# Small products moved from one PSUM bank into the score banks, row sums a slot later, half of the value gathers on GpSimd

## The diff under test

The mean, the variance, the transposed values and the projection go into the score bank that is written second in a step; that bank alternates from step to step. The scores of that half wait for the drain. Row sums, normalisation and projection take one slot more. ScalarE gathers value windows 1 and 3, GpSimd 0 and 2. The transposed values lose their bias, which moves through the output weights into the output bias, and are copied by ScalarE and not by VectorE. The query parts get a second buffer, and the orders of the DMA issues and of VectorE's small work change.

```diff
-TAPS_AT = [2, 2, 2, 1, 1, 1, 0]
-TURNED = (TURN + LEAD) % NWIN
+TAPS_AT = [(0, 1), (0, 1), (0, 1), (1, 1), (0, 1), (1, 1), (1, 0)]
+V_ACT = [1, 3]
+V_POOL = [0, 2]
...
-        Pq = sb("Pq", [128, 3, ROW], BF16)
+        Pq = [sb(f"Pq{b}", [128, 3, ROW], BF16) for b in range(2)]
...
+        side = [ps[:, b, 0:ROW] for b in range(2)]
...
# GpSimd
+                for k in V_POOL:
+                    half = slice(PX * (k % 2), PX * (k % 2) + PX)
+                    nc.gpsimd.tensor_copy(Vsel[par][half, w, k // 2], Vpx[b][half, bass.ds(win[k], 1)])\
+                        .then_inc(v_pooled, 1)
...
# ScalarE
+            def keep_vt(t, sub, bank):
...
+                nc.scalar.activation(Vt[:, :, w0 * HEADS:(w0 + nw) * HEADS, 0:HD],
+                                     ps[0:PX, bank, 0:nw * 128].rearrange("q (m w e) -> q m w e", m=2, e=HD),
+                                     ACT.Copy).then_inc(vt_sb, 1)
...
-                for k in range(TOPK):
+                for k in V_ACT:
...
# VectorE, a step
+                    if w == 0 and fresh:
+                        centre(t, side[n % 2])
+                    if w == 2 and g >= 2:
+                        add(d if u > 1 else d - 1, (u - 2) % UNITS, g - 2, n % 2)
                     if w == TURN and not (last and u == UNITS - 1):
-                        copy_max(g + 1)
+                        copy_max(g + 1, n % 2)
...
                     if more:
-                        row_max(n, au, aw, halves(aw)[0])
+                        row_max(n, au, aw, 1 - n % 2)
...
+                    if w == 1 and g >= 2:
+                        normalise(g - 2, u % 2)
...
+                    if more:
+                        row_max(n, au, aw, n % 2)
...
# TensorE, a step
+                    turned, bank = None, n % 2
                     scores_t(g, u, w)
+                    if w == 0 and fresh:
+                        mean(t, side[bank], max_done, place(held, bank))
+                        turned = (cen_ready, t + 1)
+                    if w == 1 and behind:
+                        values_t(lag, 0, bank, max_done, place(held, bank))
+                        turned = (vt_sb, lag * 2 + 1)
+                    if w == 2 and g >= 2:
+                        project(g - 2, (u - 2) % UNITS, bank, max_done, place(held, bank))
+                        turned = (proj_added, g - 1)
+                    if w == 3 and fresh:
+                        variance(t, side[bank], max_done, place(held, bank))
+                        turned = (std_ready, t + 1)
                     if w == TURN and not (last and u == UNITS - 1):
-                        transpose_max(g + 1, held, (aw - 1) % NWIN if more else LAST)
+                        transpose_max(g + 1, held, bank)
+                        turned = (mt_copied, g + 2)
+                    if w == 5 and behind:
+                        values_t(lag, 1, bank, max_done, place(held, bank))
+                        turned = (vt_sb, lag * 2 + 2)
...
                     if more:
-                        scores(n, halves(aw)[0])
+                        scores(n, 1 - bank)
                     if w > 0:
                         weighted(g, u, w - 1)
...
+                    if w == 1 and behind:
+                        keys(lag, *empty)
+                        empty = (k_res, lag + 1)
                     if w == 3 and behind:
-                        values_t(lag, 1, *empty)
-                        empty = (vt_sb, lag * 2 + 2)
+                        values(lag, *empty)
+                        empty = (vs_ready, lag + 1)
...
                     if w == 6 and fresh:
                         queries(t, *empty)
+                    if more:
+                        if turned is not None:
+                            hold(pe, "pe", *turned)
+                        scores(n, bank)
```

More of the change, by code:

```diff
@@ L197, in attention @@
         vt_sb = sem("vt_sb")
-        q_stored = sem("q_stored")
+        q_stored = [sem(f"q_stored{b}") for b in range(2)]
         k_stored = [sem(f"k_stored{b}") for b in range(2)]
@@ L263, in bodies, with place @@
                 body(d, d == 0, d == duos - 1)
[L265 to L271, removed]
+        def place(n, half):
+            return n * 2 + (half == n % 2) + 1
         def late(d, u, first):
@@ L419, in _ @@
             store_idx(0)
-            hold(sp, "sp", q_stored, 6 * 16 * NWIN)
+            for b in range(2):
+                hold(sp, "sp", q_stored[b], K_USES[b] * 96)
             hold(sp, "sp", cleared, 4)
@@ L451, in slot @@
                     load_xp(d, u)
[L452 to L455, removed]
                 if prev:
@@ L460, in slot @@
                 if u == 2:
-                    hold(sp, "sp", v_gathered, d * (UNITS * NWIN * TOPK))
+                    hold(sp, "sp", v_gathered, d * (UNITS * NWIN * len(V_ACT)))
+                    hold(sp, "sp", v_pooled, d * (UNITS * NWIN * len(V_POOL)))
                     store_idx(1)
[L463 to L473, removed]
                 ahead = g + Q_BUFS - 1
-                if g + 1 < duos * UNITS:
-                    lay_max(g + 1)
                 if ahead < duos * UNITS:
-                    hold(sp, "sp", q_stored, (ahead // UNITS + 1) * (6 * 16 * NWIN))
+                    for b in range(2):
+                        hold(sp, "sp", q_stored[b], (ahead // UNITS + 1) * (K_USES[b] * 96))
                     hold(sp, "sp", st_ready, g * NWIN)
@@ L482, in slot @@
                     load_x(e, u + 1)
-                if behind:
+                if u == 0 and not first:
+                    store_u(d - 1, LAST - 2)
+                if before is not None:
+                    store_u(*before)
+                if prev:
+                    rsums_to_dram(g - 1, (u - 1) % 2)
+                if load is not None:
+                    store_x2(*load)
+                if not last and u == 10:
+                    hold(sp, "sp", idx_ready, e * 2 + 2)
+                    store_idx(0)
+                if g + 1 < duos * UNITS:
+                    lay_max(g + 1)
+                if prev:
+                    rsums_spread(g - 1, (u - 1) % 2)
+                if behind:
+                    store_vt(e, u - 1)
+                    store_vs(e, u - 1)
+                if not last and u == LAST:
+                    load_vh(e, 0)
+                if behind:
+                    store_q(e, u - 1)
                     store_k(e, u - 1)
-                if not last and LAST <= u < UNITS - 1:
+                if not last and LAST < u < UNITS - 1:
                     load_vh(e, u - LAST)
@@ L518, in _ @@
             regs = [pool.alloc_register(f"pool_win{k}") for k in range(TOPK)]
+            vregs = [pool.alloc_register(f"pool_vwin{k}") for k in range(TOPK)]
             def square(t, after):
@@ L540, in gather_k, with fetch_v, gather_v @@
                         .then_inc(k_gathered, 1)
+            def fetch_v(u, w):
+                pool.load(vregs, idxrow[0:1, u // NWIN, bass.ds((u % NWIN * NWIN + w) * TOPK, TOPK)])
+            def gather_v(g, u, w):
+                b, par = u // NWIN, u % 2
+                hold(pool, "pool", pv_done, (g - 2) * NWIN + w + 1)
+                win = {k: pool.snap(vregs[k], min_val=0, max_val=WINDOWS - 1) for k in V_POOL}
+                for k in V_POOL:
+                    half = slice(PX * (k % 2), PX * (k % 2) + PX)
+                    nc.gpsimd.tensor_copy(Vsel[par][half, w, k // 2], Vpx[b][half, bass.ds(win[k], 1)])\
+                        .then_inc(v_pooled, 1)
             def split_max(g):
@@ L562, in _ @@
             split_max(0)
+            pool.wait_ge(v_loaded[0], 32 * NWIN)
+            for w in range(NWIN):
+                fetch_v(0, w)
+                gather_v(0, 0, w)
             def slot(d, u, first, last):
@@ L568, in slot @@
                 for w in range(NWIN):
+                    if w == 1 and u <= LAST and not last:
+                        square(e * NWIN + u, e * NWIN - 9 + min(u, 2))
+                    if w == (6 if 1 <= u <= NWIN and not last else 5) and load is not None:
+                        square2(load[0] * NWIN + load[1], e * NWIN + (0 if last else min(u, LAST) + 1))
                     if w == TURN - 1 and not (last and u == UNITS - 1):
                         split_max(g + 1)
+                    if not (last and u == UNITS - 1):
+                        if w == 0 and u + 1 == NWIN:
+                            hold(pool, "pool", v_loaded[1], d * (32 * NWIN) + 32 * NWIN)
+                        if w == 0 and u + 1 == UNITS:
+                            hold(pool, "pool", v_loaded[0], e * (32 * NWIN) + 32 * NWIN)
+                        fetch_v((u + 1) % UNITS, w)
+                        gather_v(g + 1, (u + 1) % UNITS, w)
                     if not (last and u >= UNITS - 2):
@@ L723, in slot @@
                         first_q(lag)
-                    if w == 1 and behind:
+                    if w == 6 and load is not None and not behind:
```

(130 more changed lines are left out.)

167 lines of the change are left out of this document (80 added, 87 removed).

## The computation

```python
xn = ln_c(x)                                   # over the 64 channels
qkv = windows(xn) @ qkv_w + qkv_b              # 49 windows x 64 pixels
logits = q.mean(pixels) * SCALE @ k.mean(pixels).T
r_idx = top_k(logits, 4)                       # 4 windows for each window
attn = softmax((qh * SCALE) @ kh[r_idx].T)     # 8 heads, 256 keys
out = attn @ vh[r_idx]
lepe = conv3x3(v, groups=64)
x = x + (out + lepe) @ wo_w + wo_b
t = tokens(x); t = t + spectral_mixer(ln_t(t)) # not touched
```

## The kernel as it stood

| what | before |
|---|---|
| median of the timed runs | 3680.7 us (3680.46 to 3686.25) |
| the profiled execution, its span | 3674.97 us, 3673.1 us |
| TensorE busy | 2817.6 us (77%) |
| VectorE, ScalarE, GpSimd busy | 61%, 59%, 32% |
| stretch 950 to 1300 us: TensorE, VectorE, ScalarE, GpSimd busy | 293.58, 263.55, 264.92, 158.57 us of 350 |
| stretch 950 to 1300 us: granted clock, DMA share | 0.93, 0.49 |
| row maximum on VectorE (line 896) | 1568 x 681 ns |
| one tap of the convolution on VectorE (line 885) | 448 x 706 ns |
| copy of selected keys on GpSimd (line 539) | 3136 x 333 ns |

### Its profile

The page is one execution under the profiler, slowest core; times in us unless marked ns, Lnnn a source line. Parts: engine busy times, 40 slices in busy tenths (PEclk is TensorE's granted clock), DMA queues, the critical chain, the costliest instruction groups (busy, mean ns, idle before and its releaser), DMA issues. The chain is left out here.

```text
span 3673.1 us, 140543 instructions
## 1 busy us (share of the span) xinstructions
PE 2817.6 (77%) x47950; PEld 1786.4 (49%) x47950; DVE 2251.1 (61%) x3740; ACT 2167.0 (59%) x4972; POOL 1163.7 (32%) x3712
## 2 busy tenths in 40 slices
PE   4515878888888888888888888888878357899955
PEld 1203545554554554555554555545555126777745
DVE  3235678678767866776787687678756253444412
ACT  1103767777787777677777777777878222333300
POOL 1012445445434543444454345344444000000000
PEclk9999998998999899889989989998989676999967
DMA  2342544554455455445545544554422585899889
GB/s 75 104 98 73 142 125 106 137 150 109 112 151 132 107 131 146 107 106 153 135 108 127 140 119 106 142 147 103 100 50 45 74 234 161 171 189 183 179 221 290
DMA packets 829345, 485.53 MB, mean 132 GB/s; under 512 B 571591, under 2 KB 808520, under 8 KB 823528
## 3 DMA queue, kind: packets, MB, share of 16 engines
q1 hardware_dynamic: 766032, 410.50, 45.4%
q10 hardware_dynamic: 62720, 67.46, 7.0%
HBM read 264.57 MB, written 209.19 MB: 129 GB/s over the span
## 5 line engine op out<-in xcount | busy, mean ns | idle before, releaser
L539 POOL COPY Ksel<-Kexp 96x128 int32 x3136 | 915.9, 333 | 1119.7 <-PE ps L1159 1034.5
L896 DVE TENSOR_REDUCE Mx<-ps 128x2 f32<-128x512 f32 x1568 | 1036.3, 681 | 253.9 <-PE ps L1141 247.8
L745 ACT ACTIVATE Pr<-ps 128x1024 f32<-128x1024 f32 x784 | 800.7, 1021 | 498.5 <-PE ps L1159 457.8
L665 ACT ACTIVATE Vsel<-Vpx 64x72 f32 x3136 | 815.5, 260 | 96.1 <-DMA Vpx<-v_dram 25.7
L1141 PE MATMUL ps<-Ksel,Qbd 96*128 96x256 bf16 x3136 | 642.5, 289 | 79.3 <-DVE Mx L896 67.8
L1177 PE MATMUL ps<-Pr,Vsel 128*9 128x64 f32 x25088 | 530.4, 228 | 67.6 <-ACT O L673 35.6
L1159 PEld LDWEIGHTS ps<-Qbd,Ksel 99*128 99x128 bf16 x6272 | 438.3, 102 | 168.3 <-issue 150.8
L1159 PE MATMUL ps<-Qbd,Ksel 99*128 99x128 bf16 x6272 | 510.3, 227 | 3.9 <-DMA Qbd<-MT 3.1
L1177 PEld LDWEIGHTS ps<-Pr,Vsel 128*9 128x9 f32 x25088 | 385.8, 94 | 259.3 <-issue 258.2
L1141 PEld LDWEIGHTS ps<-Ksel,Qbd 96*128 96x128 bf16 x3136 | 209.3, 100 | 380.7 <-issue 302.0
L885 DVE SCALAR_TENSOR_TENSOR XT<-VH,taps,XT 128x448 f32<-128x448 f32 x448 | 316.2, 706 | 30.5 <-DVE XT L885 1.0
(11 more groups left out here) (164 smaller groups left out, 3213.4 us busy)
## 6 DMA issues: line engine op xcount, KB each, us to landing
q_dram<-Pq SPq DMA_DIRECT2D x336, 112.0 KB, 2.1
k_dram<-Pk SPq DMA_DIRECT2D x336, 112.0 KB
Kexp<-k_dram ACTq DMA_DIRECT2D x112, 336.0 KB, 4.1
Qbd<-q_dram SPq DMA_DIRECT2D x224, 168.0 KB, 3.3
Vpx<-v_dram ACTq DMA_DIRECT2D x224, 126.0 KB
s_dram<-S SPq DMA_DIRECT2D x8, 2048.0 KB, 13.6
Sin<-s_dram SPq DMA_DIRECT2D x64, 256.0 KB, 5.3
z_dram<-Zs SPq DMA_DIRECT2D x128, 128.0 KB, 2.4
```

Source lines behind the costliest of these rows:

```text
L539: nc.gpsimd.tensor_copy(dst[:, w, :, k, :], src[:, :, bass.ds(win[k] * (PX // 2), PX // 2)])\
L665: nc.scalar.activation(Vsel[par][half, w, k // 2], Vpx[b][half, bass.ds(win[k], 1)], ACT.Copy).then_inc(v_gathered, 1)
L745: nc.scalar.activation(Pr[k][:].rearrange("q c p h x -> q (c p h x)"), ps[:, ST0 + 2 * k:ST0 + 2 * k + 2, :].rearrange("q a b -> q (a b)") ...
L896: nc.vector.tensor_reduce(Mx[u % 2][:, 2 * half:2 * half + 2, w], ps[:, half, :].rearrange("q (p k) -> q p k", p=2), AX.X, ALU.max).then_i ...
```

## Forecast, written ahead of the run

TensorE, waiting in its own order, was taken to bound the attention stage. At most 162 us saved, a third given back, nothing counted for the gathers: 3570 us predicted, between 3470 and 3690 us.

## On the chip

The edit cost 1.1% of the run time.

The changed kernel took 3719.64 us (3710.26 to 3724.73) against 3680.58 us (3668.8 to 3686.25) of the kernel before: a ratio of 1.0107, with a 95% interval of 1.0076 to 1.0139. It is slower, by 39 us or 1.1%. The span of its profiled execution is 3717.8 us.

What follows compares the result with a forecast made beforehand.

Steps and rivals of the forecast that it cites:

- The waits in the shared small bank: Attention stage, TensorE: four waits totalling 92.4 us from 600 to 2000 us would be attacked, giving at most 162 us.
- The drains in the score banks are nearly covered: Second score half: a 0.62 us drain after 0.24 us latency stands against 0.39 and 0.63 us of TensorE work.
- drains that do not fit: Attention slots: four or five drains in each of 56, each 0.8 us late, cost about 200 us; slower 0.19.
- The waits of score products for row maxima stay at 34.5 us: TensorE, 600 to 2000 us: score products' 34.5 us of waiting for row maxima would remain unchanged.
- Convolution slots gain little because VectorE fills them: Attention slots with the convolution: nearly filled by VectorE, so they gain little; no separate size given.
- Half of the gathers on GpSimd is worth nothing: Value gathers: halving takes about 408 us off ScalarE, but it releases few TensorE waits, so nothing was counted.

## Review

### Why the prediction was wrong

The main cause of the slower time is the order of the two score halves. The change turns it in every step, so that the bank for a small product is the one drained first. But convolution slots 8 to 13 have a small product in a score bank in two steps of seven. In most of the other five the same bank is written last in one step and first in the next with only 0.61 us of other products between, and TensorE waits about 0.54 us for the row maximum. From 100 to 2760 us TensorE's waits for row maxima grew from 65.5 to 226.4 us. With the order turned only in the steps that hold a small product, and nothing else touched, they were 51.1 us and the kernel took 3616.54 us, beside 3662.66 us for the kernel before: 0.988 of it and not 1.0107, about 83 us less.

- **The waits in the shared small bank would go: right for the waits, not shown for the time.** Of the 92.4 us (600 to 2000 us) of projection, transposed values, value image and second variance, 11.4 + 12.3 = 23.7 us are left. The projection, whose row sums are now a slot older, waits 11.4 us and not 37.7. That such waits turn into time one for one, as the sum took them, is not shown: 175.3 us less of waiting for row maxima gave about 83 us.
- **The drains in the score banks are nearly covered: right.** They cost 25.1 us in that stretch. The way to the other side that the prediction named, drains that do not fit, at about 3720 us, hit the measured time by luck: the drains would have had to cost about 200 us over the stage and cost 25.1 x 2450 / 1400 = 44 us (an estimate from that stretch).
- **The waits of score products for row maxima stay at 34.5 us: wrong, and this is the step that failed.** They rose to 116.5 us, by 82.0 us, more than the 68.7 us that the first point won. The prediction carried them over as a constant, though the diff changes the order that sets them. What had to be read is the distance, in TensorE's own work, between two writes of one bank: 0.61 us of transposed scores against 0.16 us to start a row maximum, 0.69 us to do it and 0.14 us until TensorE goes on.
- **Nothing was counted for the moved loads and steps: wrong, second in size.** The mean of a new duo moved two steps ahead and then waited for its x (2.4 us), and the second convolution image was queued behind key stores that had become later. Slots 0 and 8 of a duo went from 20.78 and 24.25 to 26.50 and 29.78 us. With the mean one step later and the load ahead of the key stores the kernel took 1.001 of the time before; with this and the order put right it took 3570.62 us, 0.9747. The two losses are separate. That this is also the forecast's 3570 us is partly luck: the kernel before took 3663.93 us beside it, so the gain was 93 us and not 110.
- **Nothing was counted for TensorE's clock: wrong, in the other direction.** In the attention stage the granted clock was 0.92 before and 0.97 after, and the same 36115 matmuls were busy for 50.6 us less. With both losses mended the clock was 0.97 too. So part of the gain that the forecast put down to waits seems to have come with the clock; how large a part, no run separates.
- **Convolution slots gain little because VectorE fills them: half right.** Slots 9 to 13 were 22.26 us before and 22.08 us after. But VectorE was busy for 81% of them before and 85% after, and with the order put right they came to 21.2 us, so the row-maximum wait, too, held them.
- **Half of the gathers on GpSimd is worth nothing: wrong by a small term.** With all gathers back on ScalarE the changed kernel took 1.0177 and not 1.0107 of the time before, so the move gave about 26 us: a gain in slots 3 to 7 (22.59 us against 24.02) and a smaller cost in slots 9 to 13 (22.08 against 21.35). It was no cause of the loss.

Not settled: turning the order in every step of the kernel before, alone, cost only 0.3% (3674.54 against 3663.93 us) although the waits for row maxima doubled to 131.2 us. There the wait for GpSimd's split maxima fell from 55.8 to 21.1 us and the mean granted clock rose from 0.911 to 0.922. That small products between the halves had hidden the turn is argued and not shown: how much of it each of them hid was not tried.

### What to carry to other kernels

When two banks are filled in turn and drained by another engine, write down for each bank what stands between one write and the next in the writer's own order: reversing the order from step to step makes that distance short for one of them, and the drain (here 0.99 us with both hand-overs) must fit in it. Turn the order only in the steps that need it. When a consumer is moved earlier, or a producer's last step later, follow the transfer between them through its queue: one load behind six stores made one slot of each duo 5.5 us longer, and 4.8 us of it went when the load was issued ahead of them.

A total of waits is not a price in time: read beside it the busy time and the granted clock of the same stretch.

### What the runs showed of the hardware

TensorE ran at a granted clock of 1.00, which is 2.4 GHz, from 1825 to 1830 us of the changed kernel. After it had been idle for 6.25 us at the stall of slot 8, its granted clock was 0.50 in the stretch from 1836.6 to 1843 us, which is 1.2 GHz, and 0.98 from 1843 to 1848:

```profile
1825.00:1830.00 5.00, 3.87 (x80) 2.64 (x82) 2.14 (x4) 2.98 (x6) 2.43 (x11) 1.00 0.75 256
...
1836.60:1840.00 3.40, 3.24 (x16) 2.06 (x17) 2.75 (x4) 0.88 (x1) 0.73 (x3) 0.50 0.71 142
1840.00:1843.00 3.00, 3.00 (x25) 0.81 (x27) 0.66 (x2) 0.56 (x3) 0.33 (x2) 0.50 0.23 38
1843.00:1848.00 5.00, 3.45 (x81) 2.44 (x69) 4.86 (x13) 2.43 (x4) 2.20 (x6) 0.98 0.27 65
```

The projection in it took 3.25 us, against 1.69 us in each of the next two slots. So this stall of TensorE cost more than its length.

A shorter wait went ahead of such a fall in the kernel before. In the convolution slot at 1870 us TensorE waited 1.34 us for the split maxima and then 0.65 us for a row maximum, and from 1874 to 1880 us its granted clock was 0.50:

```profile
1870.00:1872.00 2.00, 0.48 (x6) 0.20 (x3) 2.00 (x5) 1.88 (x6) 1.22 (x5) 1.00 0.62 169
...
1874.00:1880.00 6.00, 5.40 (x52) 3.16 (x51) 3.93 (x6) 3.48 (x9) 2.29 (x6) 0.50 0.45 83
```

The other convolution slots of that duo show such a fall too, and the mean granted clock of its slots 9 to 13 was 0.86. In the changed kernel, where TensorE hardly waits for the split maxima and waits about 0.54 us at a time for row maxima, the same slots had 0.95. That these waits make the difference is not shown: no run changed them alone.

A tap, which reads two operands from SBUF, took 706 ns on VectorE before, 756 ns with half of the value gathers on GpSimd, and 722 ns with them back on ScalarE; the row maximum, which reads PSUM, took 681 ns before and 689 ns in both of the others. The Trainium skill, page "SBUF — State Buffer", section "Who interferes with whom", says that a VectorE instruction with two SBUF inputs contends with a GpSimd instruction that reads SBUF. The runs agree for the taps, by 34 ns; that they took 16 ns more than in the kernel before even with the gathers on ScalarE has no cause shown here.
